# Reciprocals spread by one transposition, inverse degrees from one column, and score masks on GpSimd from the second graph on

**Profiler page.** The page is one execution under the profiler, slowest core; times in us unless marked ns, Lnnn a source line. Parts: engine busy times, 40 slices in busy tenths (PEclk is TensorE's granted clock), DMA queues, the critical chain, the costliest instruction groups (busy, mean ns, idle before and its releaser), DMA issues. The chain is left out here.

```text
span 1817.7 us, 37518 instructions
## 1 busy us (share of the span) xinstructions
PE 1662.0 (91%) x13393; PEld 947.1 (52%) x13393; DVE 1538.8 (85%) x3299; ACT 1168.2 (64%) x2193; POOL 435.9 (24%) x416
## 2 busy tenths in 40 slices
PE   4887699999999899999999999999999999999776
PEld 2553266455664466555664556545664556644123
DVE  4755589979999699988999799997999799986983
ACT  3985498467974489546984589656983688735102
POOL 4410001104520144102520044102531044202400
PEclk8999799999999999999999999999999999999998
DMA  7401320135200541015300351006310341003200
GB/s 196 152 1 38 79 71 2 36 61 162 71 25 1 105 140 48 24 25 136 121 25 12 78 155 60 25 8 144 118 35 14 76 125 57 1 2 58 81 1 12
DMA packets 123138, 117.40 MB, mean 65 GB/s; under 512 B 72384, under 2 KB 98240, under 8 KB 122944
## 3 DMA queue, kind: packets, MB, share of 16 engines
q1 hardware_dynamic: 122944, 114.85, 23.8%
HBM read 77.08 MB, written 4.19 MB: 45 GB/s over the span
## 5 line engine op out<-in xcount | busy, mean ns | idle before, releaser
L1467 DVE TENSOR_TENSOR uT<-uT,G 128x512 f32<-128x512 f32 x752 | 502.3, 677 | 19.1 <-PE G L1111 18.6
L1110 PE MATMUL G<-onehot,high 128*128 128x512 f16 x776 | 295.1, 380 | 41.4 <-DVE uT L1467 32.6
L773 ACT ACTIVATE masked<-masked,negmax 128x1024 f32<-128x1024 f32 x256 | 299.3, 1169 | 52.0 <-DVE negmax L1302 51.4
L982 PE MATMUL AB<-ident,masked 128*128 128x128 f32 x2048 | 316.1, 279 | 15.4 <-ACT probT L784 10.7
L784 ACT ACTIVATE probT<-AB 128x512 f32<-128x512 f32 x512 | 304.9, 606 | 33.6 <-PE AB L982 27.0
L982 PEld LDWEIGHTS AB<-ident,masked 128*128 128x128 f32 x2048 | 247.3, 143 | 115.6 <-issue 31.7
L1111 PE MATMUL G<-onehot,low 128*128 128x512 f16 x776 | 294.5, 380 | 0.0
L711 POOL TENSOR_SCALAR edge<-raw 128x1024 uint8<-128x1024 int32 x64 | 235.8, 3684 | 185.9 <-DMA raw<-in_adj_dram 151.1
L1302 DVE CUSTOM_DVE_ANT_0 masked<-AB,edge 128x1024 f32<-128x1024 f32 x192 | 233.1, 1214 | 17.1 <-PE AB L982 14.9
L972 PE MATMUL AB<-stack 128*128 128x512 f16 x512 | 157.4, 390 | 22.7 <-DVE negmax L1302 10.9
L1110 PEld LDWEIGHTS G<-onehot,high 128*128 128x128 f16 (+1 forms) x776 | 75.3, 97 | 160.7 <-issue 101.8
(11 more groups left out here) (180 smaller groups left out, 2670.9 us busy)
## 6 DMA issues: line engine op xcount, KB each, us to landing
raw<-in_adj_dram SPq DMA_DIRECT2D x128, 512.0 KB, 3.7
stack<-probT SPq DMA_DIRECT2D x128, 128.0 KB, 2.5
ah<-in_x_dram SPq DMA_DIRECT2D x8, 512.0 KB, 4.1
ax<-in_x_dram SPq DMA_DIRECT2D x8, 512.0 KB, 4.4
out_dram<-hc SPq DMA_DIRECT2D x8, 512.0 KB, 4.7
edgeT<-edge SPq DMA_TRANSPOSE x64, 3.3
rows<-in_rows_dram SPq DMA_DIRECT2D x1, 320.0 KB, 4.9
probT<-in_wihT_dram SPq DMA_DIRECT2D x1, 192.0 KB, 3.3
```

What stands on the lines that cost most here:

```text
L773: nc.scalar.activation(masked[:, s % WINDOWS, :], masked[:, s % WINDOWS, :], ACT.Exp, scale=-1.0, bias=negmax[:, s:s + 1], accum_out=rowsu ...
L982: last = nc.tensor.transpose(PT[:, j, t * P:(t + 1) * P], masked[:, s % WINDOWS, m * P:(m + 1) * P], ident[:, :])
L1110: nc.tensor.matmul(bank, high[:, t, :], hot[:, half(j)], start=True, stop=False)
L1467: nc.vector.tensor_tensor(uT[:, half(j)], uT[:, half(j)], wait_filled(dve, turn), op=ALU.max).then_inc(empty(turn), 1)
```

**Timings so far.**

| | before |
|---|---|
| time, median of 3 runs | 1810.8 us (1810.09 to 1815.83) |
| profiled execution, time / span | 1819.46 us / 1817.7 us |
| TensorE busy | 1662.0 us (91%) |
| VectorE busy | 1538.8 us (85%) |
| ScalarE busy | 1168.2 us (64%) |
| GpSimd busy | 435.9 us (24%) |

**Computes.**

```python
h = relu(layernorm(x)); x = x + attention(h, adj)   # 4 heads; scores where adj == 0 are -1e9; softmax; then Wo, bo and a layer norm
h = relu(layernorm(x)); x = x + gated(h, adj)       # 3 layers: m = h @ weight[i]; aggr = A^T m; GRU cell
h = relu(layernorm(x)); x = x + pooled(adj, h)      # max over the first 25 neighbours, [h, agg] @ W + b, relu
h = relu(layernorm(x)); x = x + convolved(h, adj)   # 2 layers: h @ w_root + (A1^T h / deg) @ w_rel + b, elu
```

**Change tried.** Three parts, and the constants of the scheduler with them. (1) GpSimd copies `rinv` spread over 32 columns a head into `spread`, and TensorE transposes that once. (2) `degwide` goes; the transposition of the inverse degrees reads one column, broadcast. (3) The mask of graphs 2 to 8 is made by GpSimd; that of the first stays on VectorE. The due times (`OFFSETS` and others) are new, so the order of jobs differs on all engines. In the first graph `raw1` and `x_load` are also put behind the `stack` transfers.

```diff
-PERIOD, BEGIN, STEP, RECUR, LAYER = 267.28, 253.75, -1.37, 71.46, 42.82
-CHOOSE, SLOT, CONVOLVE, SLACK = 193.02, 3.07, -633.5, 0.01
-EDGE, EDGE1, RANK, TURN_EDGE = 281.74, -1048.47, -36.37, 573.58
+PERIOD, BEGIN, STEP, RECUR, LAYER = 235.75, 221.39, -1.52, 109.24, 28.43
+CHOOSE, SLOT, CONVOLVE, SLACK = 192.91, 3.33, -475.25, 0.01
+EDGE, EDGE1, RANK, TURN_EDGE = 171.6, -1102.25, 27.54, 589.32
...
-        add("sp", 2.4, ("x_load", g), *both("x_add", g - 1), lag=2.2, due=due)
+        add("sp", 2.4, ("x_load", g), *both("x_add", g - 1), *([] if g else [("stack", g, HEADS - 1)]), lag=2.2, due=due)
...
-                add("dve", 0.6, ("barred", g, t), ("raw", g, t),
+                add("pool" if g else "dve", 3.7 if g else 0.6, ("barred", g, t), ("raw", g, t),
...
-            add("dve", 0.09, ("recip", g, t), ("exp", g, HEADS * t + HEADS - 1), ("turn_recip", g, t - 2), due=due)
-            add("pe", 0.45, ("turn_recip", g, t), ("recip", g, t), ("weigh", g, t, 1), due=due)
+            add("dve", 0.09, ("recip", g, t), ("exp", g, HEADS * t + HEADS - 1), ("spread", g, t - 2), due=due)
+            add("pool", 0.6, ("spread", g, t), ("recip", g, t), ("turn_recip", g, t - 2), due=due)
+            add("pe", 0.12, ("turn_recip", g, t), ("spread", g, t), ("weigh", g, t, 1), due=due)
...
+                def spread_recip(g, t):
+                    n = count(g, TILES, t)
+                    pool.wait_ge(recip_ready, n + 1)
+                    if n >= 2:
+                        pool.wait_ge(recip_turned, n - 1)
+                    nc.gpsimd.tensor_copy(spread[:, t % 2, :].rearrange("p (a b) -> p a b", a=HEADS),
+                                          rinv[:, t % 2, :].unsqueeze(2).to_broadcast([P, HEADS, HEAD])).then_inc(recip_spread, 1)
+
+                def barred_tile(g, t):
+                    if g == 0:
+                        return
+                    if g == 1 and t == 0:
+                        pool.wait_ge(barred_ready, TILES)
+                    if t < 2:
+                        pool.wait_ge(edge_ready, TILES * (g - 1) + t + 1)
+                    if t == 2:
+                        pool.wait_ge(edge_turned, 16 * TILES * g)
+                    pool.wait_ge(raw_loaded[t % 2], 16 * (g * PER_HALF + t // 2 + 1))
+                    nc.gpsimd.tensor_scalar(barred_of(t), raw[:, t % 2, :], 0.0, -BIG, op0=ALU.is_equal,
+                                            op1=ALU.mult).then_inc(barred_ready, 1)
...
-                    pe.wait_ge(recip_ready, n + 1)
-                    for hd in range(HEADS):
-                        last = nc.tensor.matmul(O[HEAD * hd:HEAD * (hd + 1), P:2 * P],
-                                                rinv[:, t % 2, hd:hd + 1].to_broadcast([P, HEAD]), ident[:, :],
-                                                start=True, stop=True)
-                    last.then_inc(recip_turned, 1)
+                    pe.wait_ge(recip_spread, n + 1)
+                    nc.tensor.transpose(O[:, P:2 * P], spread[:, t % 2, :], ident[:, :]).then_inc(recip_turned, 1)
...
-                    turn_half(f"{g}.degrec{j}", j, lambda t: degwide[:, t, :])
+                    turn_half(f"{g}.degrec{j}", j, lambda t: deg[:, t:t + 1].to_broadcast([P, P]))
...
-                    link(nc.vector.reciprocal(deg[:, :], deg[:, :]))
-                    nc.vector.tensor_copy(degwide[:, :, :],
-                                          deg[:, :].unsqueeze(2).to_broadcast([P, TILES, P])).then_inc(degwide_ready, 1)
+                    nc.vector.reciprocal(deg[:, :], deg[:, :]).then_inc(deg_ready, 1)
```

More of the change, by code:

```diff
@@ L41 @@
 MOST_KEY = (SLOTS - FIXED) * 2 * TILES + 2 * TILES - 1
-PERIOD, BEGIN, STEP, RECUR, LAYER = 267.28, 253.75, -1.37, 71.46, 42.82
-CHOOSE, SLOT, CONVOLVE, SLACK = 193.02, 3.07, -633.5, 0.01
-EDGE, EDGE1, RANK, TURN_EDGE = 281.74, -1048.47, -36.37, 573.58
[L45 to L51, removed]
+PERIOD, BEGIN, STEP, RECUR, LAYER = 235.75, 221.39, -1.52, 109.24, 28.43
+CHOOSE, SLOT, CONVOLVE, SLACK = 192.91, 3.33, -475.25, 0.01
+EDGE, EDGE1, RANK, TURN_EDGE = 171.6, -1102.25, 27.54, 589.32
+LATE, RAW, TABLE = 3, 4, -316.13
+OFFSETS = {"affine_a": -17.8, "bhigh": -27.3, "blow": 204.7, "exp": 17, "gate_in": -627.3, "gather": 27.3,
+           "keep": -7.2, "masked": -20.7, "max": -71.4, "onehot": 113.1, "output": -63.6, "pick": -56.5,
+           "pool": 9, "prob_T": -239.3, "project": -98.9, "rank": 27.2, "rank_T": -46.6, "recip": 97,
+           "row_counts": 29.5, "rstd_y": -26.1, "scale": 51.3, "scores": -422.2, "shift_a": 53.2, "stats_b":
+           76.9, "stats_c": 6.9, "tanh_n": -6.7, "tanh_r": -5, "turn_b": 74.9, "turn_bias": 3, "turn_deg":
+           -1.4, "turn_maxdeg": 5.6, "turn_prob": -16.9, "weigh": 46.4, "x_mid": 60.9, "x_scale": 3.9,
+           "x_stats": 71.5, "y_add": -40.5, "y_mean": 74.3}
 RINGS = {"a": 4, "b": 3}
@@ L287, in choose @@
         for t in tiles:
-            add("sp", 2.4, ("raw1", g, t), ("edge1", g, t - 1) if t else ("edge1", g - 1, TILES - 1), lag=2.0,
+            add("sp", 2.4, ("raw1", g, t), ("edge1", g, t - 1) if t else ("edge1", g - 1, TILES - 1), *([] if g else [("stack", g, HEADS - 1)]), lag=2.0,
                 due=due + EDGE1 if g else 60)
@@ L331, in choose @@
             turns=[(f"{g}.degree", "b", ("deg", g))])
-        add("dve", 1.04, ("deg", g), ("degree", g), due=due)
+        add("dve", 0.25, ("deg", g), ("degree", g), due=due)
         for j in halves:
@@ L472, in program @@
         rinv = sb("rinv", [P, 2, HEADS], f32)
+        spread = sb("spread", [P, 2, P], f32)
         attU = sb("attU", [P, NODES], f32)
@@ L494, in program @@
         deg = sb("deg", [P, TILES], f32)
-        degwide = elu_e[:, :, :].rearrange("p a b -> p (a b)").rearrange("p (t c) -> p t c", t=TILES)
         degrec = sb("degrec", [P, NODES], f32)
@@ L539, in program @@
         picked = [[sem(f"picked{g}_{j}") for j in range(HALVES)] for g in range(BATCH)]
-        pool_done, degwide_ready = sem("pool_done"), sem("degwide_ready")
+        recip_spread = sem("recip_spread")
+        pool_done, deg_ready = sem("pool_done"), sem("deg_ready")
         d_ready, dhigh_ready, dlow_ready = sem("d_ready"), sem("dhigh_ready"), sem("dlow_ready")
@@ L712, in edge1_tile @@
                                             op1=ALU.mult).then_inc(edge1_ready, 1)
-                does = {"idents": idents, "rstd_b": rstd_of("b"), "rstd_c": rstd_of("c"),
+                does = {"barred": barred_tile, "spread": spread_recip, "idents": idents, "rstd_b": rstd_of("b"), "rstd_c": rstd_of("c"),
                         "rstd_d": rstd_of("d"), "rstd_y": rstd_tile("y"),
@@ L1162, in turn_deg @@
                 def turn_deg(g, j):
-                    pe.wait_ge(degwide_ready, g + 1)
-                    turn_half(f"{g}.degrec{j}", j, lambda t: degwide[:, t, :])
+                    pe.wait_ge(deg_ready, g + 1)
+                    turn_half(f"{g}.degrec{j}", j, lambda t: deg[:, t:t + 1].to_broadcast([P, P]))
                 def turn_d(g, j):
@@ L1287, in barred_tile @@
                 def barred_tile(g, t):
[L1288 to L1292, removed]
+                    if g:
+                        return
+                    dve.wait_ge(raw_loaded[t % 2], 16 * (t // 2 + 1))
                     nc.vector.tensor_scalar(barred_of(t), raw[:, t % 2, :], 0.0, -BIG, op0=ALU.is_equal,
@@ L1308, in recip @@
                     if count(g, TILES, t) >= 2:
-                        dve.wait_ge(recip_turned, count(g, TILES, t) - 1)
+                        dve.wait_ge(recip_spread, count(g, TILES, t) - 1)
                     nc.vector.reciprocal(rinv[:, t % 2, :],
```

**Estimate beforehand.** VectorE was taken to bound the attention stretches, about half of each period, with TensorE close behind. Two thirds of VectorE's 46.6 us, 31 us, came off 1810.8, giving 1780 us, range 1760 to 1803; TensorE's 17.3 us added nothing.

**After the run.** The kernel needs nearly the same time, 0.48% more.

The changed kernel took 1822.01 us (median of 19 runs, 1816.64 to 1831.27) against 1814.98 us for the kernel before (19 runs). The ratio is 1.0048, 95% interval 1.0038 to 1.0058: 7 us slower. The mean granted TensorE clock is 0.978 in both profiled executions, so over the whole span the clock is not the difference.

The account below looks back on a forecast made before the run.

Parts of the forecast that it names:

- The attention stretches are bound by VectorE, with TensorE close behind: Mid-run attention overlapping neighbour selection, from 900 and 1080: VectorE busy 15.00 of 15 us, so the limit; TensorE 14.87 and 14.93.
- Two thirds of VectorE's 46.6 us of masks and wide copies, 31 us: VectorE-bound half of each period: masks 41.0 us and wide copies 5.6 us leave VectorE; two thirds, 31 us, counted as gained.
- 17.3 us off TensorE by spreading the reciprocals with one transposition: Spreading the reciprocals on TensorE: 27.2 us becomes 64 transpositions at 0.154 us, 9.9 us; only makes VectorE's gain possible.
- Masks should be early, a tile's heads take far longer than 3.68 us: GpSimd's 56 masks, about 3.68 us each, 206 us more, should be ready early, with two raw tiles buffered.
- case for "slower": Attention: rstd behind GpSimd's masks, stretched VectorE operations, new waits; 0.2 us per 256 masked score tiles, 51 us, near 1830; chance 0.09.
- Startup and the last graph's end change little: Outside the middle of the run, at the start and the last graph's end, little change; no us were assigned.
- VectorE's ops are stretched while GpSimd streams: VectorE operations beside GpSimd's masks take longer; one part of the 51 us slower case, not sized alone.

**Why the prediction was wrong.**

The forecast was 1780 us (faster); 1822.0 us was measured, 7 us more than before. In what follows "old order" and "new order" are the job orders of the kernel before and of the changed kernel.

**The main cause.** In the old order VectorE's time was not on the path, and the new order that the change came with is slower in itself. The runs that show it all used the first graph's adjacency for the masks of all graphs. With the masks of graphs 2 to 8 loaded by a transfer, and so on no compute engine, in the old order, the kernel took 1797.2 us against 1802.1 with them on VectorE, the attention of a graph 100.7 us in both: 5 us by the medians, 1.3 by the ratios to the kernel before. With that done and the reciprocals and degrees changed, the new order took 1805.5 us against 1795.9 in the old: 9.6 us lost. GpSimd's masks add about 2 us there (1807.3). Together that is +5 of the +7 us. How the last two divide is not settled: the runs of the new order with transferred masks had a lower granted clock (0.9805 against 0.9825 and 0.9831), and at equal clock an estimate gives some 6 us to each. If the new order itself brings the lower clock, which was not tested, the split is nearer to what was measured.

**"The attention stretches are bound by VectorE, with TensorE close behind": the step that failed.** VectorE showed 15.00 busy us of 15, TensorE 14.87 and 14.93, and I took the fuller one for the limit. In the old order, taking the masks out left TensorE's rows as they were (14.78 and 15.00 us of 15) and opened gaps on VectorE (14.40 and 14.65). As I read it, each engine works through a fixed list and waits for the other's last result; the step from score to score did not shorten when one link's neighbour work went. That holds for the old order. In the new order, with the masks put back on VectorE at the places planned for GpSimd, the kernel took 1842.8 us, 20.7 more than with GpSimd's masks, so there VectorE's work does count. TensorE's matmul rows also say less than they seem to: matmuls recorded as 0.38 us long start 0.22 us apart. The Trainium skill ("Perfetto Trace Analysis", Tensor Engine Instruction (MATMUL, LD_WEIGHTS)) says that the end of a matmul in a profile is estimated and not observed, and the trace agrees with it in so far.

**Two thirds of VectorE's 46.6 us of masks and wide copies, 31 us: both factors missed.** The 46.6 us were counts times means, but neighbouring records overlap: with the masks on VectorE one of 0.68 us starts at 1062.44 and the next operation at 1063.04, so it costs 0.60. Over the span VectorE's busy time fell by 25.2 us for 56 masks (1529.8 to 1504.6), 0.45 each, not 0.733. Of the relief 1 to 5 us reached the time (from 8 gained to 5 lost by the intervals). The share of two thirds had no row behind it.

**17.3 us off TensorE by spreading the reciprocals with one transposition: mis-sized and worth little there.** The new transpositions show 17.5 us in place of 27.2, so 9.7 went; I had divided the transposes' sum by their count where they run in rows of four and eight, while this one stands alone at 273 ns. Together with the inverse degrees the part brought 1.3 us in the old order without masks on an engine, which the intervals don't resolve; in the new order with masks on VectorE it brought 12.1 us, and in the old order with masks on GpSimd it cost 10.4. There the spread copy is one more job in GpSimd's queue: it ends 2.15 us after its reciprocal, against 0.82 us without masks in that queue. It has no worth of its own apart from the order.

**"Masks should be early, a tile's heads take far longer than 3.68 us": right on the length and on the masks.** The masks on GpSimd took 3.64 us and no masked score is recorded as waiting for one. What was missed is who stands behind a mask. With only the masks moved, in the old order, the kernel took 1834.7 us, 18.7 more: the small inverse deviations of the attention's layer norm come out 2.10 us after their variance instead of 1.48, and VectorE's idle time for them rose from 8.0 to 21.6 us. The forecast's case for "slower" named this queue, VectorE's longer operations and "the reordered program opens new waits". I priced them together at 51 us against the gain and gave slower 9 in 100. In the changed kernel the inverse deviations come 1.18 us after their variance, and the order charges for it as said above.

**The scheduler's new constants were read as a detail.** With none of the new operations the new order alone took the kernel to 1854.9 us, 39 us more than before. They moved every job on every engine, and no row of the old trace could price that; the range should have been wider for it, upwards above all.

**"Startup and the last graph's end change little": missed, both ways.** The first graph became 7.5 us shorter, and the second 3.9. The next five lost 13.3 us together, and the last graph, from its first masked score to the end, 3.9. The forecast had no term for any of these.

**"VectorE's ops are stretched while GpSimd streams": right, and smaller than its relief.** In the changed kernel the convolution's last step rose from 702 to 987 ns (9.1 us in all) and the one-hot operation from 763 to 805 (7.6 us). That is a good part of why VectorE's busy time fell by 23 us only. The convolution step's rise is there with masks on no engine too, so it comes with the order, which puts it beside GpSimd's addition of beta.

What stays open: which places of the new order lose the time was not followed further. The longest gap in an attention holds a wait of 2.52 us for a convolution step, but at its end the new order is only 0.8 us behind the old. With transferred masks TensorE's clock fell to its lower level for 3.4 us at the start of three graphs of five in the new order and of none in the old; those graphs took 1.7 us longer than the others, and what in the order makes it fall was not tested. Nor was it tested whether an order exists that keeps GpSimd's masks harmless without the loss. The relief cannot be told from none by these intervals.

**What to carry to other kernels.**

Where two engines both show full windows, neither share says which is the limit. Take the work off one of them altogether, in the unchanged order, before paying for it on another engine: here that would have said "about 5 us, not 31" ahead of everything else. Moving an operation to a lightly loaded in-order engine is priced by who stands behind it in that queue, and a reordered schedule is a change of its own: time old operations in the new order and new operations in the old one. Look at the granted clock graph by graph too: its mean over the span was the same before and after, and it still fell at new places. An input-dependent loop must be held fixed when an experiment alters data.

**What the hardware showed that I had not expected.**

How long a VectorE operation is held up depends on what GpSimd runs. GpSimd's two-input addition held VectorE's two-input operation to its end. From the changed kernel's timelines, GpSimd and then VectorE:

```profile
1044.17 2.35 POOL L726 TENSOR_TENSOR ax<-ax,rows 128x1024 f32<-128x1024 f32 x1 [22.31 <-DMA ax<-in_x_dram]
```

```profile
1044.89 2.18 DVE L1561 SCALAR_TENSOR_TENSOR hT<-avg,hT 128x512 f32<-128x512 f32 x1
```

The addition ends at 1046.52 and the VectorE operation, 0.69 us long when undisturbed, ends at 1047.07. In each of its six meetings with the addition in this run this convolution step ended 0.54 or 0.55 us after it. The Trainium skill ("SBUF — State Buffer", SBUF: two separate sides) says that the shared port pair is an exclusive lock held for the whole instruction, and here the trace agrees. Beside GpSimd's one-input operations of 3.65 us, the masks and their uint8 likes, it does not: the VectorE operation that began 10 ns after such a one took 1.18 us, 0.83 more than its usual, and not 3.65 more, and no VectorE operation beside one was held longer than 0.9 us. The same convolution step as above, with transferred masks, ended 1.6 us after the start of the uint8 operation beside it, seven times out of seven, and in the changed kernel one that began 2.87 us into such an operation took its usual 0.69 us. The measurement decides: a 3.65 us one-input GpSimd operation on int32 held VectorE for at most a quarter of its length, at its start.

The same mask takes GpSimd 3.64 us and VectorE 0.73, five times as long.
